# Routing in pieces, one-hot matrices in two operations, and first up steps between the batches' normalising and turning

### What does this kernel compute?

```python
def _L1_ffn_ref(x, gate_w, gate_b, w1, b1, w2, b2, w3, b3, ws1, bs1, ws2, bs2, ws3, bs3):
    xf = x.reshape(-1, 512)                       # layer-normalised rows
    probs = jax.nn.softmax(xf @ gate_w.T, axis=-1)
    _, idx = jax.lax.top_k(probs + gate_b, 6)     # routing
    weights = jnp.take_along_axis(probs, idx, axis=1)
    cw = jnp.einsum('tk,tke->te', weights, jax.nn.one_hot(idx, 16))
    for e in range(16):
        h = jax.nn.silu(xf @ w1[e].T + b1[e]) * (xf @ w3[e].T + b3[e])
        y = y + cw[:, e:e + 1] * (h @ w2[e].T + b2[e])
    z = jax.nn.silu(xf @ ws1.T + bs1) * (xf @ ws3.T + bs3) @ ws2.T + bs2   # shared part
    return y + z
```

### Which lines change?

The logits' turning uses one set of four banks in place of two, so the batches take turns. Batches 0 and 1 are turned before U0; batches 2 and 3 behind U0 and U1, with the logits one batch later and the softmax behind U1. Routing pieces stand inside the up steps, ahead of the product of either half (`routing(n, 0)`, `routing(n, 1)`), and the low halves follow each product. The one-hot matrices of one tile of 128 tokens are made by two broadcast comparisons in place of 2 K scalar ones, with the factor `token` put on by ScalarE. The list of rows is ready at another step (`ROWS_AT`), and the first experts' weights are fetched at step 22 (28 in the first layer) in place of step 20.

```diff
+    HOTS = 4 if BIASED else 2
+    FIRST_R = 2
+    OWNED, OWNER, TABLES, ROWS_AT = (((8, 0), (8, 1), (9, 0), (9, 1)) if BIASED else
+                                     ((4, 1), (5, 1), (6, 1), (12, 0)))
 # SyncE
-                    if s == 20:
+                    if s == (22 if BIASED else 28):
...
                         fetch(0)
 # ScalarE
+                def hot(T):
+                    act.wait_ge(hot_set, T + 1)
+                    act.activation(hsel[:, T % HOTS, :, 0:BLOCKS], hsel[:, T % HOTS, :, 0:BLOCKS], ACT.Identity,
+                                   scale=token[:, T:T + 1]).then_inc(hot_ready, 1)
+                def up(p, t):
+                    n = B * p + t
+                    for h in range(2):
+                        gate(n, h)
+                        for T in hots(n, h):
+                            hot(T)
+                        if n < 2 and h == 1:
+                            deviation_of(n + 3)
+                            rows_scalar(n + 2)
+                        if n != 1:
+                            upper(n, h)
 # TensorE
+                columns(0)
...
+                logits(0)
+                columns(1)
                 for s in range(STEPS):
+                    what, p, t = STEP[s % 8][0], s // 8, int(STEP[s % 8][1])
+                    (up if what == "U" else down)(p, t)
+                    if s < 2:
+                        logits(s + 1)
+                        columns(s + 2)
+                    if s == 1:
+                        pe.wait_ge(lo_ready, KD * B)
+                        logits_back(0, 5)
+                        logits(3)
+                        for b in range(1, B):
+                            logits_back(b, (5, 6, 7, 4)[b])
 # GpSimd: the stage's early pieces now stand behind the first weights' split
+                pair_lo(0)
                 if layer == 0:
                     for i in range(EARLY):
                         stage.high(pool, pool.tensor_copy, i)
                         stage.low(pool, i)
 # VectorE
                 def hot(T):
-                    wait(dve, hot_mm, T - 1)
-                    for k in range(K):
-                        dve.tensor_scalar(lsel[:, T % 2, k, :], iota[:], slo[:, T, k:k + 1], None, ALU.is_equal)
-                        ins = dve.tensor_scalar(hsel[:, T % 2, k, 0:BLOCKS], iota[:, 0:BLOCKS],
-                                                shi[:, T, k:k + 1], token[:, T:T + 1], ALU.is_equal, ALU.mult)
-                    ins.then_inc(hot_ready, 1)
+                    wait(dve, hot_mm, T - HOTS + 1)
+                    for to, value, width in ((lsel, slo, P), (hsel, shi, BLOCKS)):
+                        many = [P, K, width]
+                        ins = dve.tensor_tensor(to[:, T % HOTS, :, 0:width],
+                                                iota[:, 0:width].unsqueeze(1).to_broadcast(many),
+                                                value[:, T, :].unsqueeze(2).to_broadcast(many), ALU.is_equal)
+                    ins.then_inc(hot_set, 1)
                 def up(p, t):
                     n = B * p + t
+                    routing(n, 0)
+                    product(n, 0)
+                    if n == 0:
+                        stats_of(3)
+                    routing(n, 1)
+                    if n != 1:
+                        lower(n, 0)
+                    product(n, 1)
+                    if n != 1:
+                        lower(n, 1)
                 for s in range(STEPS):
-                    what = STEP[s % 8]
-                    (up if what[0] == "U" else down)(s // 8, int(what[1]))
-                    if s < 4:
-                        ranks(s)
...
-                    if 10 <= s < 18:
-                        hot(2 * s - 20)
-                        hot(2 * s - 19)
-                    if s == 19:
-                        rows()
+                    what, p, t = STEP[s % 8][0], s // 8, int(STEP[s % 8][1])
+                    (up if what == "U" else down)(p, t)
+                    if s < 2:
+                        columns_low(s + 2)
+                    if s == 1:
+                        softmax()
+                        lower(1, 0)
+                        lower(1, 1)
```

More of the change, by code:

```diff
@@ L1126, in mixture @@
                 sli = sb(route, tag + "sli", [P, 2, NT, K], I32)
-                shi = sb(route, tag + "shi", [P, NT, K])
-                slo = sb(route, tag + "slo", [P, NT, K])
+                shi = sb(route, tag + "shi", [P, NT, K], F16)
+                slo = sb(route, tag + "slo", [P, NT, K], F16)
                 tnum = sb(route, tag + "tnum", [1, 2, BLOCKS], I32)
+                with ExitStack() as turn:
+                    lgT = sb(turn, tag + "lgT", [P, 3, S])
                 with ExitStack() as ranking:
@@ L1150, in mixture @@
             w2lo = sb(early, tag + "w2lo", [P, 2, D], F32R)
+            hid = sb(early, tag + "hid", [P, 2, S])
             with ExitStack() as turn:
+                first = sb(turn, tag + "first", [P, TB, S])
                 xn = sb(turn, tag + "xn", [P, TB, D])
[L1153 to L1156, removed]
+            act_parts = sb(early, tag + "act_parts", [P, 2, 2, 2, S], F32R)
+            ahi, alo = act_parts[:, :, 0, :, :], act_parts[:, :, 1, :, :]
             if layer == 0:
@@ L1180, in mixture @@
         chain, shifted, exp_done, tri_ready = sem("chain"), sem("shifted"), sem("exp"), sem("tri")
-        chosen_ready, place_mm, hot_ready, hot_mm, rows_ready, table_ready = (
-            sem(n) for n in ("chosen", "place", "hot", "hot_mm", "rows", "table"))
+        chosen_ready, place_mm, hot_set, hot_ready, hot_mm, rows_ready, table_ready = (
+            sem(n) for n in ("chosen", "place", "hot_set", "hot", "hot_mm", "rows", "table"))
         raw_in, raw_free = sems("raw_in", 2), sems("raw_free", 2)
@@ L1224, in bank, with hots @@
             return OB + i % 2
+        def hots(n, h):
+            point = n - FIRST_R - 4 if not BIASED else 2 * (n - FIRST_R - 4) + h
+            return range(2 * point, 2 * point + 2) if 0 <= point < NT // 2 and (BIASED or h == 0) else ()
         def prepared(step):
@@ L1297, in _ @@
                         sp.wait_ge(cw_out, 16)
+                        for t in range(TB):
+                            sp.wait_ge(xn_out[t], 16 * B)
                         sp.wait_ge(rows_ready, 1)
@@ L1339, in logits_scalar @@
                     act.wait_ge(lgT_mm, b + 1)
-                    act.copy(lgT[:, b, :], ps[:, 4 * (b % 2), :]).then_inc(lgT_ready, 1)
+                    wait(act, lg_tr, b - 2)
+                    act.copy(lgT[:, b % 3, :], ps[:, 4, :]).then_inc(lgT_ready, 1)
                 def put_rows(T):
@@ L1344, in put_rows, with rows_scalar @@
                     act.dma_start(xn_d[P * T:P * T + P, 0:D], xn[:, T % TB, :]).then_inc(xn_out[T % TB], 16)
-                for b in range(B):
+                def rows_scalar(b):
                     act.wait_ge(g["s_ln"], B * NTH + b + 1)
@@ L1361, in _ @@
[L1361 to L1369, removed]
+                        act.copy(xhi[:, k, S * b:S * b + S], ps[:, 4 + k, :]).then_inc(hi_ready, 1)
@@ new lines, in probabilities @@
+                def probabilities():
+                    act.wait_ge(shifted, 1)
+                    act.activation(pr[:], lg[:, :, 0:E], ACT.Exp).then_inc(exp_done, 1)
+                    if layer == 0:
+                        act.activation(red[:], lg[:, :, E], ACT.Exp, scale=-1.0).then_inc(exp_done, 1)
+                def hot(T):
+                    act.wait_ge(hot_set, T + 1)
+                    act.activation(hsel[:, T % HOTS, :, 0:BLOCKS], hsel[:, T % HOTS, :, 0:BLOCKS], ACT.Identity,
+                                   scale=token[:, T:T + 1]).then_inc(hot_ready, 1)
@@ new lines, in gate, with upper @@
+                def gate(n, h):
+                    act.wait_ge(gate_mm, 2 * n + h + 1)
+                    wait(act, alo_ready, 2 * n + h - 1)
+                    c = FIRST + 2 * (n // B) + h
+                    bias = b13[:, 0, c:c + 1] if BIASED else 0.0
+                    act.activation(hid[:, h, :], ps[:, 2 * h, :], ACT.Silu, bias=bias).then_inc(silu_done, 1)
+                def upper(n, h):
+                    act.wait_ge(act_done, 2 * n + h + 1)
+                    wait(act, down_mm, 4 * n - 4)
+                    act.copy(ahi[:, n % 2, h, :], hid[:, h, :]).then_inc(ahi_ready, 1)
@@ new lines, in up @@
+                def up(p, t):
[9 more added lines that the diff above has]
+                            upper(n, h)
+                rows_scalar(0)
+                deviation_of(1)
@@ L1371, in _ @@
+                columns_scalar(0)
+                act.wait_ge(par_in, PARAMS)
+                act.copy(gwhi[:], gw[:]).then_inc(gwhi_ready, 1)
+                if BIASED:
+                    act.wait_ge(brow_tr, 1)
+                    act.copy(brow[:], ps[0:2 * CHUNKS, 0, 0:P]).then_inc(brow_ready, 1)
                 for h in range(2):
@@ L1373, in _ @@
                     split_hi(h)
```

(134 more changed lines are left out.)

65 lines of the change are left out of this document (17 added, 48 removed).

### Where does the old version spend its time?

The page is one execution under the profiler, slowest core; times in us unless marked ns, Lnnn a source line. Parts: engine busy times, 40 slices in busy tenths (PEclk is TensorE's granted clock), DMA queues, the critical chain, the costliest instruction groups (busy, mean ns, idle before and its releaser), DMA issues. The chain is left out here.

```text
span 2340.1 us, 36964 instructions
## 1 busy us (share of the span) xinstructions
PE 1949.5 (83%) x10825; PEld 1586.1 (68%) x10825; DVE 1224.3 (52%) x2573; ACT 816.2 (35%) x1315; POOL 1018.5 (44%) x747
## 2 busy tenths in 40 slices
PE   4648879988883777888868888899999879999995
PEld 2337767776662455556546666699999869989994
DVE  6875554322322896877975576434444324434442
ACT  3552111113332476667654111123333223323331
POOL 5524633734443587888631001034333323333431
PEclk8779989999996678998979899999999989999998
DMA  9566656698965685223641000474659796564444
GB/s 345 176 232 209 189 173 218 214 307 208 254 160 133 143 225 130 36 43 42 187 161 72 30 27 1 189 208 79 159 126 319 227 317 174 146 163 84 77 80 108
DMA packets 131458, 372.68 MB, mean 159 GB/s; under 512 B 20456, under 2 KB 24424, under 8 KB 126104
## 3 DMA queue, kind: packets, MB, share of 16 engines
q1 hardware_dynamic: 82232, 265.41, 35.6%
q0 software_dynamic: 33600, 79.73, 18.5%
q10 hardware_dynamic: 15456, 25.37, 3.1%
HBM read 209.93 MB, written 151.86 MB: 155 GB/s over the span
## 5 line engine op out<-in xcount | busy, mean ns | idle before, releaser
L1595 PE MATMUL ps<-f_wb,f_xThi 128*128 x2088 | 538.2, 340 | 35.8 <-issue 27.1
L1717 POOL DMA_INDIRECT y_scratch<-f_yo,f_rows x150 | 238.3, 1589 | 494.5 <-issue 277.2
L1595 PEld LDWEIGHTS ps<-f_wb,f_xThi 128*128 128x128 f32 x2088 | 372.1, 193 | 63.5 <-issue 54.5
L1595 PE MATMUL ps<-f_wb,f_xTlo 128*128 x1044 | 347.0, 332 | 0.0
L745 POOL TENSOR_TENSOR a_elo<-a_e,a_ehi 128x1024 f16<-128x1024 f32 x128 | 283.3, 2226 | 87.8 <-ACT a_ehi L803 85.7
L1614 PE MATMUL ps<-f_wb,f_hThi 128*128 (+2 forms) x822 | 276.1, 417 | 24.3 <-DVE f_hTlo L1948 23.1
L1966 DVE TENSOR_TENSOR f_g<-ps,f_bb 128x352 f32<-128x352 f32 x111 | 58.2, 525 | 339.2 <-PE ps L1595 333.6
L1690 POOL DMA_INDIRECT f_xg<-xn_scratch,f_rows x150 | 159.9, 1066 | 170.0 <-PE ps L1579 112.0
L1595 PEld LDWEIGHTS ps<-f_wb,f_xTlo 128*128 128x128 f32 x1044 | 201.1, 193 | 0.0
L979 DVE TENSOR_REDUCE a_nmax<-ps 128x1 f32<-128x512 f32 x256 | 163.9, 680 | 58.1 <-PE ps L835 57.7
L1440 ACT ACTIVATE f_yo<-ps,f_share 128x512 f32<-128x512 f32 x150 | 103.3, 689 | 250.2 <-PE ps L1614 221.8
(11 more groups left out here) (246 smaller groups left out, 3833.4 us busy)
## 6 DMA issues: line engine op xcount, KB each, us to landing
f_wb<-w_scratch SPq DMA_DIRECT2D x16, 2816.0 KB
w_scratch<-f_stage_up SPq DMA_DIRECT2D x27, 1024.0 KB
w_scratch<-a_stage_up SPq DMA_DIRECT2D x25, 1024.0 KB, 5.3
f_stage_raw<-in_f_w_dram SPq DMA_DIRECT2D x29, 768.0 KB, 7.3
f_wb<-w_scratch SPq DMA_DIRECT2D x16, 1024.0 KB
w_scratch<-f_stage_down SPq DMA_DIRECT2D x108, 128.0 KB
w_scratch<-a_stage_down SPq DMA_DIRECT2D x100, 128.0 KB, 2.4
f_wb<-w_scratch SPq DMA_DIRECT2D x8, 1536.0 KB
```

What stands on the lines that cost most here:

```text
L1595: mm = pe.matmul(out, xt[:, b % 2, k, :], weights(at, w, k, low), start=(m == 0), stop=(m == 3 * KD - 1))
L1717: pool.indirect_dma_start(y_d, bass.IndirectOffsetOnAxis(ap=rows_of[:, b:b + 1], axis=0), yo[:, b % 3, :], None, bounds_check=ROWS + SPARE ...
```

### How long did it take before?

| quantity | value |
|---|---|
| median of three runs (lowest to highest) | 2336.12 us (2335.35 to 2341.99) |
| profiled execution, its time / its span | 2341.96 us / 2340.1 us |
| TensorE busy over the span | 1949.5 us (83%) |
| VectorE busy over the span | 1224.3 us (52%) |
| second layer, chain of waits: first two up steps | begin at 1260.53, 22.07 us for 96 matmuls |
| second layer, chain of waits: a later up step | 10.97 us for 48 matmuls |
| second layer, chain of waits: last down step ends | about 1510 |
| 1220 to 1240 us: TensorE busy, granted clock | 12.41 of 20 us, 0.66 |
| 320 to 340 us: TensorE busy, granted clock | 9.73 of 20 us, 0.83 |
| 1420 to 1440 us: TensorE busy, granted clock | 11.96 of 20 us, 0.74 |

### Did it help?

The kernel now needs 2.5% less time.

The kernel after takes 2276.94 us (median of 4 runs, 2274.3 to 2283.28), the kernel before 2335.76 us beside it. The ratio is 0.9746, 95% interval 0.9719 to 0.9773: the change makes the kernel 59 us faster. The profiled execution of after took 2279.03 us, its span is 2277.2 us.

The account below looks back on a forecast made before the run. TensorE was taken to set the pace of both shared stages, held up by VectorE's order; -30 - 28 (waits) - 8 (clock) + 8 (starts) + 3 (fetch) = -55 us, or 2281 us, range 2258 to 2312.

Parts of the forecast that it names:

- The main cause: Shared stages of both layers: routing pieces ahead of VectorE's residual additions delay TensorE's down steps, 37.5 and 33.6 us.
- The waits: Down steps' waits for residual additions: about 30 us back of 37.5 (second layer), 28 of 33.6 (first).
- The clock: TensorE's granted clock falls to 0.74 to 0.83 around the gaps; some 8 us more to come back.
- The start: Start of each layer: 6 to 12 us new idle time, nearly even overall, perhaps 4 us worse in each.
- The fetches: Second layer's first weights fetched two steps later, about 16 us of work left to hide it: 3 us cost.

### Why was the prediction right, and which terms were off?

The prediction was 2281 us, in a range of 2258 to 2312; measured were 2276.94 us.

**The main cause.** The kernel is 59 us faster because routing work of VectorE no longer stands, in that engine's program order, ahead of the residual additions that free the banks into which the down steps write, as the prediction had it. TensorE's wait for these additions fell from 37.5 to 13.6 us in the second layer and from 33.6 to 7.6 us in the first, and the stage from the first down step on became 35 us shorter in each layer (235.5 to 200.1, 291.8 to 256.8). With the pieces left inside the up steps and only the old scalar matrices put back, the wait in the second layer was 17.2 us and the kernel took 2292 us; with the pieces spread behind up and down steps again besides, two steps later than before the change, it was 49.0 us and the kernel took 2376 us. With all pieces behind the up steps' products and the cheaper matrices kept, it was 63.2 us and 2389 us. The place of the pieces is the gain; the cheaper matrices add some 12 us by the stretches, and could add nothing to 0.9% by the timed intervals.

**The waits.** Of 37.5 us in the second layer and 33.6 us in the first, 30 and 28 us were to come back. That was too much: 23.9 and 26.0 us came back. What stays in the second layer, 13.6 us, has three main sources. The first gap, 2.0 us, follows the softmax. Gaps of 1.5 and 2.6 us follow up steps with the rankings of two pieces (1.1 + 1.1 + 0.7 + 0.7 + 1.2 us each), which with their products last longer than a half step. Two gaps of 3.1 us follow up steps in which, or in the step before which, VectorE waited 5.0 us for a one-hot buffer that TensorE hadn't read; in the second case two of its comparisons also took 2.05 and 1.93 us beside GpSimd.

**The clock.** Some 8 us more were to come from TensorE's clock, which was too little. The steps lost 35.4 + 35.1 = 70.5 us, the waits 49.9; the other 20.6 us are the same 1,120 and 896 matmuls at a higher clock (mean granted clock of the steps 0.94 and 0.91 before, 0.99 and 0.98 after). Twelve matmuls of a down step, in the chain of waits of the kernel before, took 5.46 us behind a gap of 5.3 us and 3.03 us behind one of 1.3 us:

```profile
1290.64 5.46 PE ps L1540 x12
...
1342.75 3.03 PE ps L1540 x12
```

In the kernel after, the same part of the first down step, behind 2.0 us, is at full speed:

```profile
1261.99 3.03 PE ps L1583 x12
```

**The start.** It was to be nearly even, perhaps 4 us worse in each layer, as new waits of 6 to 12 us in each take the place of those for normalised rows. That was right in kind: from the first turning to the first down step it went from 61.9 to 62.7 us and from 60.9 to 60.4 us. The waits for normalised rows fell by 10.5 and 6.0 us, and those for copies of the logits and low parts rose from 1.2 and 1.8 us to 12.7 and 9.2 us. The softmax with no up step to hide it shows in the first down step, which waits 3.1 and 2.0 us behind it. With the new start, scalar matrices and the old spread of pieces two steps later, the kernel took 2376 us beside 2341: the interleaved start isn't a gain by itself.

**The fetches.** The later fetch of the first experts' weights was to cost 3 us in the second layer. That isn't seen: the first block waits 1.0 us for an addition, as before. What was not foreseen is in the first layer, where the stretch from the last down step to the second layer's first turning grew from 730.4 to 744.5 us; the prediction had no term for the first layer's fetch, which moved from step 20 to 28. GpSimd's timeline in after, 448 to 486 us:

```profile
448.04 1.29 POOL L182 TENSOR_TENSOR f_stage_down<-f_stage_raw,f_stage_down 128x512 fp32r<-128x512 f32 x1
449.28 0.20 POOL L1757 MEMSET f_hb<- 128x128 f32 x1
449.66 1.28 POOL L1752 DMA_INDIRECT f_xg<-xn_scratch,f_rows  x1 [0.18 <-issue]
...
483.49 1.63 POOL L1779 DMA_INDIRECT y_scratch<-f_yo,f_rows  x1 [14.11 <-ACT f_yo L1492]
```

The last prepared piece of weights (background work of GpSimd and the transfers) ends at 449.3 us, the shared steps at 452.1. The gathers of rows go out behind it, and the first scatter of results comes 29.7 us after TensorE's first turning of gathered rows, at 453.8 us. In the kernel before the piece ended 10.5 us ahead of the steps' end, and the scatter came 21.7 us after the turning. Most of this delay goes with the later fetch: in the kernel before with only that fetch moved to step 28, whose steps are nearly as long (288.7 us), the piece ended 4.2 us ahead of the steps' end at 488.9 us, and the scatter came 27.6 us after the turning at 489.9 us:

```profile
483.35 1.29 POOL L182 TENSOR_TENSOR f_stage_down<-f_stage_raw,f_stage_down 128x512 fp32r<-128x512 f32 x1
...
517.50 1.63 POOL L1717 DMA_INDIRECT y_scratch<-f_yo,f_rows  x1 [12.99 <-DMA y_scratch<-x_res]
```

What the delay costs isn't settled. That kernel's time was the same as before (ratio 1.0007, 0.9988 to 1.0026), and its stretch between the layers was 735.9 us. Sending the residual ahead of the last piece in the kernel after brought the scatter to 15.8 us behind the turning, but the kernel's time stayed (2279 us). The loss of up to 14 us is the difference of two single profiles, and the stretch behind the second layer's steps, whose code no run changes, varied by 14.5 us over eight of them.

That the total came out within 5 us of the forecast is partly luck. The waits gave 8 us less than forecast and the clock 13 us more, so that the steps gave 70 us where 66 were forecast. The starts and the second fetch cost nothing where 11 us were forecast, and the first layer's experts took up to 14 us that no term had.

### What carries over to other kernels?

An engine at half load can still set the pace: look at what stands ahead of the operation that frees a buffer, in that engine's program order, and move it to where the same engine waits. Of two places between steps, take the one whose next step needs nothing from that engine; here, with the same matrices and the same start, the second layer's waits were 76.3 us with all pieces behind up steps and 49.0 us with part of them behind down steps. When a load is moved in a queue, look at what stands behind it: with nothing but one fetch moved by eight steps, the first scatter came 27.6 us in place of 21.7 us after the first turning of gathered rows, though the kernel's time didn't show it.

### What did the runs show of the hardware?

Beside a GpSimd instruction, short VectorE comparisons on 16-bit data took as long as that instruction. VectorE's timeline in the kernel before, 318 to 331 us, one-hot matrices of the first layer:

```profile
321.39 0.25 DVE L1865 TENSOR_SCALAR f_lsel<-iota,f_slo 128x128 f16<-128x128 f16 x1
...
321.75 2.35 DVE L1865 TENSOR_SCALAR f_lsel<-iota,f_slo 128x128 f16<-128x128 f16 x1
324.03 2.36 DVE L1866 TENSOR_SCALAR f_hsel<-iota,f_shi,token 128x39 f16<-128x39 f16 x1
326.30 0.66 DVE L1865 TENSOR_SCALAR f_lsel<-iota,f_slo 128x128 f16<-128x128 f16 x1
```

and GpSimd's in the same kernel:

```profile
321.70 4.65 POOL L1648 TENSOR_TENSOR f_w13lo<-f_wraw,f_w13hi 128x1024 fp32r<-128x1024 f32 x2 [27.19 <-ACT f_w13hi L1332]
326.30 1.17 POOL L168 CAST f_stage_up<-f_stage_raw 128x512 fp32r<-128x512 f32 x2
```

The two split operations of GpSimd last 4.65 us together, and one comparison of VectorE, 0.25 or 0.29 us alone, goes by in each of them; beside two casts of 0.6 us, comparisons take 0.62 to 0.67 us. The largest gaps of TensorE before, 7.8 us here and 8.3 us in the second layer, both hold two such comparisons of over 2.3 us. In the first layer the matrices of a tile took 2 x (507 + 572) ns = 2.2 us before and 861 + 532 ns = 1.4 us after, on average. With no GpSimd instruction beside them they take 2 x (0.25 + 0.29) = 1.1 us and 0.42 + 0.23 = 0.65 us, so that 0.4 us of the 0.8 us gained are the operations' own and the rest is less waiting for GpSimd. The Trainium skill, "SBUF — State Buffer", section "Who interferes with whom", says that the two engines share a pair of ports, that some modes of VectorE take both ports, and that whichever engine issues first then keeps the pair for its whole instruction; the trace agrees, with 2.35 us for 0.25 us. It also says that a two-input operation of VectorE is held up by GpSimd's reads, and the trace agrees there too: a comparison of 768 elements, 0.95 us alone, took 2.05 us in the kernel after, where a GpSimd operation of 1.36 us had begun 0.1 us earlier.
